# Two attention stages of a decoder: steps of one tile placed later in the order of the other tile's units, context statistics and constants placed elsewhere

### Which function is being tuned?

```python
# stage 0: causal self-attention, weights are squares of scores (no maxima needed)
q, k, v = split(x @ Wqkv + b); q, k = rope(rmsnorm(q)), rope(rmsnorm(k))
a = causal(square(q @ k.T)); x1 = layernorm(2 * x + (a @ v) @ Wo)
# stage 1: cross-attention with a causal softmax (row maxima are subtracted)
q = x1 @ Wq + bq; k, v = ctx @ Wk + bk, ctx @ Wv + bv
x2 = layernorm(x1 + softmax(causal(q @ k.T)) @ v @ Wo + bo)
# then: ternary linear 128->512, depthwise convolution of 3 taps, SiLU, ternary 512->128
...
# later in layer 2: window and latent attention, a wide cross-attention to
# layernorm(ctx_1024), whose statistics need only the input, and a routed feed-forward
```

### What does the change do?

The steps of tile 0 between the stages are issued one unit later on PE and ACT (AT_01), and the first two steps of the maxima of stage 1 are both issued behind unit 7. The transposes `stacks(1)` are issued by PE ahead of the first weighing of tile 0. On VectorE `first_values(1)` and `first_out(0)` come ahead of `low_keys`. The queries of tile 1 are issued one unit earlier (AT_10). VectorE's `second_out(0)` leaves the end of tile 0 and goes behind the maxima of tile 1's last group; the residual and quantisation of tile 0 follow at units 5 and 9 (AT_11). The statistics of the context on VectorE go from the end of tile 1 to unit 2 of tile 0, with their inverse root on GpSimd. GpSimd's `latent_constants` go ahead of `rotated`. Two entries of FILL go. No arithmetic is added.

```diff
--- before.py
+++ after.py
@@ -89,14 +89,14 @@
 
 
 FILL = {
-    'start': 18, ('stacks', 0): 6, ('stacks', 1): 1, (0, 0, 0): 14, (0, 0, 1): 8, (0, 0, 5): 8,
+    'start': 18, ('stacks', 0): 6, (0, 0, 0): 14, (0, 0, 1): 8,
     ('ffn', 1): 6, ('ffn', 2): 24, ('window', 0): 8, ('to_wide', 0): 2, ('to_wide', 1): 30,
     'sum5': 8, 'logits': 8, 'norm': 16,
 }
 AT_00 = (0, 3, 3, 4)
-AT_01 = (1, 2, 3, 4, 4, 5, 5, 1, 1, 2, 3, 4, 6, 7, 10)
-AT_10 = (0, 1, 2, 3, 4, 4, 5, 5)
-AT_11 = (0, 3, 2, 8, 0, 1, 3, 3, 9)
+AT_01 = (1, 2, 4, 5, 4, 5, 6, 1, 1, 3, 4, 5, 7, 7, 10)
+AT_10 = (0, 1, 1, 2, 4, 4, 5, 5)
+AT_11 = (0, 2, 5, 9, 0, 1, 3, 3, 9)
 
 
 def units_before(L, t):
@@ -553,6 +553,8 @@
                         if L and i % PER_GROUP[t] == 0:
                             ahead(L, t, i // PER_GROUP[t] + 1)
                         scores(L, t, i)
+                    if (L, t, i) == (0, 0, 3):
+                        stacks(1)
                     if i % 2 or i >= UNITS[t]:
                         while weighed <= i - lag:
                             weigh(L, t, weighed)
@@ -675,7 +677,7 @@
             stacks(0)
             transpose_tiles(CTX, 6, "cT_ps", "ctx_in", (16, 16))
             values0(1)
-            attention(0, 0, [nothing, lambda: stacks(1), keys1, square_scales], AT_00)
+            attention(0, 0, [nothing, nothing, keys1, square_scales], AT_00)
             attention(0, 1, [lambda: key_stack(0), lambda: key_stack(1), nothing, values1, nothing, nothing, weight_sums] + to_second(0) + lead(1, 0) + to_second(1)[:1], AT_01)
 
 
@@ -1442,9 +1444,9 @@
                 pool.wait_ge(sig["st_ps"], LAYER)
                 g_.memset(QX[0:64, :, :].bitcast(F32), 0.0).then_inc(*did("pool_set"))
 
+            latent_constants()
             rotated()
             attention(0, 0)
-            latent_constants()
             attention(0, 1, [nothing] * 7 + to_next(0), AT_01)
             wide_zeros()
 
@@ -1461,7 +1463,7 @@
                 else:
                     g_.tensor_scalar(W2Q[:].rearrange("p c n -> p (c n)"), t, -1.0, None, ALU.max).then_inc(*did("w2q"))
 
-            attention(1, 0, to_next(1)[1:] + [nothing] * 5 + [lambda: ternary(0)], AT_10)
+            attention(1, 0, to_next(1)[1:] + [nothing] * 4 + [lambda: ternary(0), lambda: inverse_root(NK, CTX_BLOCK)], AT_10)
             def conv_weights(k):
 
                 settle()
@@ -1469,7 +1471,6 @@
                 g_.tensor_tensor(WC[:, k, :], TERN[:, 0, :], CONV[:, k, :], ALU.mult).then_inc(*did("wc"))
 
             attention(1, 1, [nothing, nothing, nothing] + to_next(0)[1:] + [lambda k=k: conv_weights(k) for k in range(3)] + [lambda: ternary(1)], AT_11)
-            inverse_root(NK, CTX_BLOCK)
             for step in to_next(1):
                 step()
             pool.wait_ge(sig["cn"], 1)
@@ -1759,8 +1760,11 @@
             squared_norms()
             first_values(0)
             query_scales()
-            attention(0, 0, [nothing, lambda: first_stacks(1), low_keys, lambda: first_values(1)], AT_00)
-            attention(0, 1, [nothing, nothing, second_stacks, raw_values1, nothing, nothing, weight_scales] + to_second(0) + lead(1, 0) + to_second(1)[:1], AT_01)
+            attention(0, 0, [nothing, lambda: first_stacks(1), nothing, nothing], AT_00)
+            first_values(1)
+            first_out(0)
+            low_keys()
+            attention(0, 1, [nothing, nothing, second_stacks, raw_values1, nothing, nothing, weight_scales, nothing] + to_second(0)[1:] + lead(1, 0) + to_second(1)[:1], AT_01)
 
 
             def second_out(t):
@@ -1794,11 +1798,12 @@
             def to_ffn(t):
                 return [lambda: second_out(t), lambda: residual(1, t), lambda: quantised(t)]
 
-            attention(1, 0, to_second(1)[1:] + lead(1, 1) + to_ffn(0)[:1], AT_10)
             def context_stats():
                 norms["context"] = norm_stats(CTX, range(NK), CTX_BLOCK)
 
-            attention(1, 1, [nothing, nothing] + to_ffn(0)[1:] + [nothing] * 4 + [context_stats], AT_11)
+            attention(1, 0, to_second(1)[1:3] + [nothing, lambda: low_queries1(1)] + [context_stats] + lead(1, 1), AT_10[:4] + (2, 4, 4))
+
+            attention(1, 1, [nothing, to_ffn(0)[0]] + to_ffn(0)[1:], AT_11)
 
             for step in to_ffn(1):
                 step()
```

### Where does the old version spend its time?

The page is one execution under the profiler, slowest core; times in us unless marked ns, Lnnn a source line. Parts: engine busy times, 40 slices in busy tenths (PEclk is TensorE's granted clock), DMA queues, the critical chain, the costliest instruction groups (busy, mean ns, idle before and its releaser), DMA issues.

```text
span 197.9 us, 4272 instructions; the slowest of 8 cores (195.5 to 197.9 us)
## 1 busy us (share of the span) xinstructions
PE 176.8 (89%) x1653; PEld 120.5 (61%) x1653; DVE 138.5 (70%) x352; ACT 89.6 (45%) x183; POOL 83.2 (42%) x113
## 2 busy tenths in 40 slices
PE   6997879788989789999986769999999999999991
PEld 5576656445645569558864324544465669889991
DVE  7666656478878765977678849888898585626163
ACT  3075964515503732927344687677665600010000
POOL 8846626899212010000025279767878731000002
PEclk9999999999999966999999999999999999999999
DMA  5899996000000000000000000000000000000000
GB/s 96 224 226 298 372 315 244 11 0 3 3 0 0 0 2 3 0 0 3 3 3 0 0 0 0 3 0 2 2 3 0 0 3 0 0 3 0 0 0 27
DMA packets 2037, 9.15 MB, mean 46 GB/s; under 512 B 353, under 2 KB 866, under 8 KB 1762
## 3 DMA queue, kind: packets, MB, share of 16 engines
q1 hardware_dynamic: 2018, 8.89, 15.4%
HBM read 8.76 MB, written 0.13 MB: 45 GB/s over the span
## 4 chain that ended last, share of the span: by engine, by line
PE 70%; DVE 13%; ACT 7%; issue 3%; DMA 3%; POOL 2%; SPq 1%; POOLq 0%; DVEq 0%
PE PS L1028 7%; PE PS L912 7%; PE PS L902 4%; PE PS L505 3%; PE PS L465 3%; PE PS L903 3%; DMA R<-in_rows 3%; PE PS L609 3%; PE PS L1045 3%; PE PS L928 2%; PE PS L420 2%; DVE NMP L1586 2%; PE PS L514 2%; PE PS L409 2%; PE PS L436 2%
## 5 line engine op out<-in xcount | busy, mean ns | idle before, releaser
L1354 POOL TENSOR_TENSOR SM<-SM,powm 128x1 f32<-128x1 f32 (+2 forms) x12 | 7.3, 611 | 49.3 <-DVE SM L1527 49.3
L1996 DVE TENSOR_REDUCE NMW<-PS 128x1 f16<-128x512 f32 x32 | 20.7, 687 | 6.3 <-PE PS L884 5.7
L1293 ACT ACTIVATE AREA<-PS,LN_LIFT 128x512 f32<-128x512 f32 x32 | 20.3, 685 | 6.7 <-PE PS L903 3.7
L1494 POOL TENSOR_TENSOR VP<-VP,AREA 128x512 f32<-128x512 f32 x16 | 20.3, 1271 | 6.0 <-ACT AREA L1293 5.2
L1073 ACT ACTIVATE AREA<-PS,LN_LIFT 128x512 f32<-128x512 f32 (+1 forms) x24 | 14.6, 633 | 18.1 <-PE PS L469 10.9
L1586 DVE TENSOR_REDUCE NMP<-PS 128x4 f16<-128x512 f32 (+2 forms) x24 | 14.4, 625 | 4.7 <-PE PS L437 4.6
L912 PE MATMUL PS<-AREA,VX 128*64 128x256 f32 x128 | 15.5, 384 | 0.0
L1353 POOL TENSOR_TENSOR SM<-SM,powm 128x1 f32<-128x1 f32 x2 | 1.1, 548 | 32.8 <-DVE SM L1527 32.8
L2009 DVE RECIPROCAL V<-PS 128x256 f32<-128x256 f32 x8 | 14.1, 1758 | 1.1 <-PE PS L921 0.8
L1028 PE MATMUL PS<-AREA,W 128*128 128x256 f32 x64 | 14.3, 379 | 0.0
L902 PE MATMUL PS<-AREA,KHL 128*128 128x512 f16 x32 | 12.3, 385 | 2.1 <-ACT AREA L1286 2.1
(11 more groups left out here) (320 smaller groups left out, 423.0 us busy)
## 6 DMA issues: line engine op xcount, KB each, us to landing
W<-in_w SPq DMA_DIRECT2D x1, 3460.0 KB, 29.5
W<-in_w SPq DMA_DIRECT2D x1, 1888.0 KB, 18.4
AREA<-in_convrows SPq DMA_DIRECT2D x1, 768.0 KB, 12.8
AREA<-in_w SPq DMA_DIRECT2D x1, 512.0 KB, 8.3
R<-in_rows SPq DMA_DIRECT2D x1, 512.0 KB, 10.0
W<-in_w SPq DMA_DIRECT2D x1, 416.0 KB, 13.6
W<-in_w SPq DMA_DIRECT2D x1, 259.0 KB, 6.6
W<-in_w SPq DMA_DIRECT2D x1, 256.0 KB, 2.8
```

The lines of the kernel that those rows point to most:

```text
L1293: f(PX[:, c % 2, kt, :], bank(3 + (NK * c + kt) % 2), ACT.Exp, scale=float(XD) ** -0.5, bias=LN_LIFT[:]).then_inc(*did("px"))
L1494: g_.tensor_tensor(XS[:, c % 2], XS[:, c % 2], PX[:, c % 2, kt], ALU.add).then_inc(*did("xadd" if kt == NK - 1 else None))
L1996: v.tensor_reduce(NMW[:, c, m:m + 1], bank(1 + n % 2 if n else 3), AX.X, ALU.max, negate=True).then_inc(*did("xmax"))
```

### How fast was the old version?

| what | value |
|---|---|
| time, 3 executions | 199.24 us median (198.35 to 201.6) |
| profiled execution, time / span of its slowest core | 199.63 / 197.9 us |
| spans of the eight cores | 195.5 to 197.9 us |
| busy in the whole span: PE, DVE, ACT, POOL | 176.8, 138.5, 89.6, 83.2 us |
| busy from 20 to 40 us: PE, DVE, ACT, POOL | 16.61, 12.11, 13.03, 11.91 us |
| busy from 40 to 50 us: PE, DVE, ACT, POOL | 8.41, 8.14, 3.59, 8.96 us |
| busy from 50 to 60 us: PE, DVE, ACT, POOL | 9.21, 8.16, 2.50, 1.93 us |
| POOL idle just before its rotation of tile 1, which starts at 12.39 us | 2.97 us |
| POOL's latent constants (lines 1419 to 1430) | 19.93 to about 22.4 us |
| DVE's context statistics (lines 1517 to 1527 on CTX) | 51.44 to about 52.9 us |

### What was predicted before the run?

PE was taken to set the pace in both attentions, its idle time ended by short serial chains through DVE, ACT and POOL. Gains of 1.0 + 0.4 + 0.5 + 0.3 = 2.2 us, of 199.24, gave 197.0 us, range 195.0 to 199.0.

### Did it help?

New time over old: 1.0092, so slower.

| what | before | changed |
|---|---|---|
| time, 6 executions each | 199.48 us median (198.35 to 201.6) | 201.06 us median (200.14 to 201.35) |
| ratio to before, 95% interval | 1 | 1.0092 [1.0056, 1.0128] |
| profiled execution, time / span of its slowest core | 199.63 / 197.9 us | 201.35 / 199.6 us |
| cores with a low PE clock near 38 us, in the profile | 0 of 8 | 5 of 8 |
| same, and the ratio, in a second session | | 5 of 8; 1.0136 [1.0084, 1.0189] |

The forecast was 197.0 us; the kernel became about 0.9% slower. Some executions were disturbed and are left out of the ratios, so that a few of them rest on three or four executions and have wide intervals, and the profiled execution of the kernel with tile 0's late steps put back (200.06 us) is one of those left out.

The account below looks back on a forecast made before the run.

Parts of the forecast that it names:

- The transposes of tile 1's key stacks, issued by PE ahead of the first weighing: Stage 0: ACT's copies can start at about 18.8 instead of 19.93 us, 1.1 us earlier, of which 1.0 us was counted.
- One more unit of scores and a weighing in PE's 1.48 us gap ahead of tile 0's transpose: Stage 0: 0.7 us of work fills PE's wait; the maxima's first steps behind unit 7 give back about 0.3; net 0.4.
- The query stack of tile 1, issued ahead of two weighings: Stage 1: the stack, starting at 39.10 us, starts some 0.7 us earlier, and the maxima with it; 0.5 us was counted.
- Tile 0's reciprocal out of the chain of maxima, against a late end of stage 1: Stage 1: the 0.95 us reciprocal leaves the chain; tile 1's reciprocal may be held back by up to 0.8; net 0.3.
- A further fall of the clock, from fewer filling matmuls and another order: PE's granted clock drops in one more stretch; a loss of 2.4 us eats the gain, giving about 199.5 us.

### Why was the prediction wrong?

**The main cause.** Issuing the query steps of tile 1 in stage 1 (projection and query stack on PE, high part and copy on ACT) one unit earlier made the kernel slower. That one move, put into the kernel before, gave 200.8 us and a ratio of 1.0097 [1.0067, 1.0127], as much as the whole change (1.0092 [1.0056, 1.0128], and 1.0136 [1.0084, 1.0189] in the same session as that run); taken out of the changed kernel, 199.4 us and 1.0036 [0.9999, 1.0074] were left. It costs in two ways: PE waits longer, and its clock falls. The table has medians over the cores of each profile, in us. ZT of tile 1 is the product of its reciprocal at the end of stage 1; "first weights" are ACT's first weights of stage 0; "low" cores ran at the lower clock (granted clock 0.50) for about 3.4 us near 38 us:

| kernel | copy of tile 1's transpose, from the first weights | from it to DVE's first maximum of tile 1 | from there to ZT of tile 1 | low cores | mean span of all cores, over executions |
|---|---|---|---|---|---|
| before | 20.42 | 4.05 | 13.48 | 0 of 8 | 195.6 and 195.7 in two sessions |
| changed, full clock, two profiles | 20.65, 20.57 | 4.64 | 13.55 | 5 of 8 twice | 197.6, and 197.3 in the second session |
| changed, low cores, two profiles | 20.57, 20.56 | 5.80, 6.03 | 13.55 | | |
| query steps put back | 20.65 | 4.05 | 13.55 | 0 of 8 | 196.0 |
| tile 0's late output and quantisation put back, full clock | 20.64 | 4.64 | 13.48 | 4 of 8 | 197.7 |
| both put back | 20.57 | 4.05 | 13.49 | 0 of 8 | 195.9 |
| changed, with 16 filling matmuls ahead of the transpose | 20.59 | 4.64 | 13.55 | 0 of 8 | 196.6 |
| before, with the early query steps alone, full clock | 21.00 | 4.64 | 13.49 | 5 of 8 | 197.3 |

At full clock the early query steps cost 0.60 us. A low core loses 1.1 to 1.6 us more; with 5 of 8 cores low that is 0.8 us in the mean of the eight in the first profile of the changed kernel and 0.9 us in the second. With about 0.1 us from the first and third columns together, ZT of tile 1 comes 1.5 us later in the mean over the cores (39.6 us from the first weights in both profiles, 38.1 us before), and the mean span rose by 1.6 us, from 195.7 to 197.3 us. The time follows the slowest core, and in the two profiles of the changed kernel and in that with the early query steps alone this was a low one. It was also one that fell again later: from ZT of tile 1 to the end, the cores of the kernel before took 140.5 to 143.5 us and those of the changed kernel 140.5 to 143.3 us, longest where the clock had a low stretch of about 7 us near 74 us or from 100 to 120 us, in the mean 141.7 us before and 141.7 and 141.5 us in the two profiles of the changed kernel. So the change did not lengthen this part. In the last row, two of the three full-clock cores ran stage 0 late, so its first column isn't to be set against the others.

**Step by step.**

- *The transposes of tile 1's key stacks, issued by PE ahead of the first weighing, were to bring 1.0 us.* The size was read in core 1, one of two cores in which PE's first weighing waited 0.75 us for POOL and ACT's copies started 4.0 us from the first weights; in the other six they started at 3.6 to 3.8 us, and in the changed kernel at 3.0 to 3.5 us. The stacks did come earlier: DVE's key stacks ended 5.1 to 5.4 us from the first weights in the changed kernel, 5.9 us in six cores before. And the first output was ready 0.65 us earlier (5.8 instead of 6.4 us). But the projection behind it started at 6.9 to 7.0 us, as before (6.9): PE has the key stack of tile 0 ahead of it in its order, and in core 2 that now waited 0.25 us for the low part of the keys (`low_keys`), which the change had put behind the output on DVE. The gain was given back one instruction later. I had followed DVE's order and not what PE does next. Something did come of it: cores whose stage 0 ran 0.6 us late, 4 of 16 in the two kernels without this part of the change, were 0 of 48 in those with it, which brings the first column's 0.2 us of loss to 0.1 us or less in the mean.
- *One more unit of scores and a weighing in PE's 1.48 us gap ahead of tile 0's transpose were to bring a net 0.4 us.* The gap did shrink to 0.75 us. With the first term this was to be 1.4 us by the end of stage 0; in the six cores that had not run late before, the transpose of tile 1 came 0.2 us later. The first two steps of the maxima, both behind the last unit, leave PE idle for 0.43 us where I had 0.3.
- *The query stack of tile 1, issued ahead of two weighings, and the maxima with it, were to bring 0.5 us.* This step has the wrong sign and decided the outcome: it lost 0.60 us at full clock, and the clock's fall came with it. The stack started only 0.3 us earlier (22.3 us from the first weights, before 22.6), as PE now waited 0.37 us for ACT's copy and 0.35 us for DVE's low part. Before, scores stood between these steps and hid both. And the maxima did not move up with the stack: the three weighings still lie ahead of them in PE's order, with the same work as before, so that the new waits add nearly their full length (0.60 of 0.72 us). First maxima came at 25.3 us instead of 24.5.
- *Tile 0's reciprocal out of the chain of maxima, against a late end of stage 1, was to be a gain of 0.3 us net.* Both halves are there, larger than I had them. In the changed kernel's chain the third group of maxima started at 29.2 us from the first weights, as before, although the chain had begun 0.8 us later. Then the end lost 0.9 us: PE's last sums waited 0.55 us for ACT, since the projection now stands ahead of the last scores, and DVE was in tile 0's quantisation until 54.24 us. Net 0.07 us lost, by the third column (13.55 against 13.48). In the trace the context statistics lay in DVE's idle time both times, so moving them is worth nothing.
- *A further fall of the clock, from fewer filling matmuls and another order, was named as the strongest way to the other side, giving 199.5 us.* The mechanism was half of what happened, but it was left out of the sum. The new order was the cause and not the fillers: with the two fillers still removed and only the query steps put back, no core fell near 38 us. And I had priced a fall at 2.4 us from two cores of one execution; the low stretch of that core 1 was about 7 us long (granted clock 0.66 from 70 to 80 us), this one 3.4 us, and it costs 1.1 to 1.6 us, on top of a gain that wasn't there.

So where the sum had gains of 1.4, 0.5 and 0.3 us, the mean over the cores shows about 0, a loss of 0.60 us and a loss of 0.07 us, and 0.8 to 0.9 us more lost to the clock.

**Why the clock fell there.** Both kernels have the same longest gap, 1.5 us ahead of the transpose of tile 1. What changed is PE's busy time around it: from 34.5 to 38.5 us it was 2.5 to 2.6 us in every core before and 1.8 to 2.1 us in the cores of the changed kernel's first profile (2.0 us in both core 2, which didn't fall, and core 4, which did; where the clock fell inside this window, the longer matmuls count in). In the four profiles with early query steps and no filling, 19 of 32 cores went to the low clock, starting between 37.1 and 39.4 us. In the other four profiles, none of 32 did; one of these was the changed kernel with 16 filling matmuls ahead of the transpose, where PE was busy for 2.65 to 3.0 us. The two waits of 0.37 and 0.35 us come right behind the gap, so PE had less to do there than before; no run separates their part from that of the gap. The Trainium skill, page "TensorE: Matmul & The Clock Gate", section "What's actually happening", has a hardware block set this clock by how busy the engine was recently. By that rule both putting the scores back and filling the gap should keep the clock up, and the runs agree: 0 of 8 low cores each. What decides which of eight like cores falls stays open: cores of the changed kernel that stayed at full clock had 1.8 to 2.1 us busy too.

Also open: 0.4 us of mean span stayed with the query steps put back (196.0 against 195.6 us), 0.3 us with tile 0's late steps put back as well. In their profiles ZT of tile 1 came 0.13 and 0.04 us later than before in the mean over the cores; where the rest arises isn't known, and both ratios' intervals hold 1.

### What carries over to other kernels?

Before moving a step of a serial chain earlier, ask of its engine's program order what used to stand between this step and the one that feeds it. If that hid the latency, the move exposes a wait, and the gain arrives only if what follows the step moves too. Where an idle gap of PE can't be closed, leave real work between the chained steps that follow it, and read the granted clock of all cores: one low stretch in five of eight cores cost 0.8 to 0.9 us in the mean, more than the two exposed waits (0.60 us), and 1.1 to 1.6 us in a core that had it.

### What was not expected of the hardware?

- POOL's 128x128 subtraction took 0.43 us, but 0.93 to 0.95 us in three of eight cores of the changed kernel (0.94 us at 18.15 us in core 2), where DVE's 128x512 multiplication of two operands in SBUF had started 0.04 us earlier and ran 0.69 us. In core 2 before it was the other way round: POOL's causal clearing was running from 17.97 us, and DVE's multiplication, which started at 18.06 us, took 1.09 us. The Trainium skill, page "SBUF — State Buffer", section "Who interferes with whom", has a DVE instruction with two SBUF inputs contend with a GpSimd instruction that reads SBUF, for a port pair that the first to issue holds for its whole instruction; in both cases the one that started second was the longer one, which agrees. No run here took it apart.
- DVE's four key stacks took 1.28 us instead of 1.70 us in core 2, with POOL's latent constants no longer beside them; over the cores of that profile it was 1.24 to 1.57 us, against 1.50 to 1.82 us before.
- The low clock in stage 1 came at the same place in two sessions and on different chips, in some cores and not in others with the same PE busy time.
